# L0 feed-forward: down projections that write slots in rows, two experts side by side on halves of the array's columns; L2 attention: scores in two pieces, with the mask added to the token columns alone

## The chip, the cores and the metric

The kernel runs on one core of a Trainium2 chip. The metric is device time in microseconds (us) from start to end of one execution. Three timed runs of the kernel before took 2859.95, 2863.31 and 2865.57 us; the median is 2863.31 us. A further execution was profiled; it took 2855.18 us, and its span from the first to the last instruction was 2853.5 us.

The names: TensorE (PE) does matrix products, and its weight loads (PEld) stand apart from the matmuls in a trace; VectorE (DVE) works elementwise and reduces; ScalarE (ACT) does functions and copies; GpSimd (POOL) does elementwise work off PSUM; SyncE (SP) issues DMAs. A matmul keeps one operand in the array (stationary, loaded by a weight load) and streams the other (moving) past it; the result goes to PSUM.

## The reference

Four layers are computed, each a cross-attention and a feed-forward, each added to the residual x of shape (32, 128, 128) with a gate. Two sublayers matter here.

The feed-forward of L0 is a soft mixture of 16 experts with 64 slots each:

```
x   = layernorm(x, norm_g, norm_b);  se = layernorm(slot_embeds) * scale
logits   = einsum("bnd,esd->bnes", x, se)
dispatch = softmax(logits, axis=1);  combine = softmax(logits over all 1024 slots)
slots = einsum("bnd,bnes->besd", x, dispatch)
gate  = gelu(slots @ Wg[e] + bg[e]);  up = slots @ Wu[e] + bu[e]      # (64, 256) for each b, e
eout  = (gate * up) @ Wd[e] + bd[e]                                   # (64, 128): rows are slots
y     = einsum("bns,bso->bno", combine, eout)                         # sum over 1024 slots
```

The attention of L2 joins 77 context keys and 128 token keys for each of 16 heads of width 8, and masks the tokens that lie ahead:

```
k, v = split(concat(mem, x) @ Wkv);  dots = q k^T * scale      # 128 queries x 205 keys
dots = where(j > i + mem_len, -inf, dots);  out = softmax(dots) v
```

The mask touches none of the first 77 columns.

## The kernel before

Each sublayer is a block of five programs, one per engine, written in order and joined by semaphores. Nothing is reordered by a scheduler: what stands next in an engine's program runs next, once its wait is met. A barrier stands between sublayers.

`l0_ffn` runs 8 turns of 4 batches ("lanes"). In a turn PE transposes the normalised x of the four lanes (L555), makes the logits (L559), transposes and applies the dispatch weights, makes the logits the other way round and transposes the combine weights (L565 to L581). Then comes the expert loop: for expert e, `gate_up(e)` (L594) streams the slots of all four lanes, 256 columns, past Wg and Wu; ACT applies gelu (L652); DVE multiplies the two into `hh` (`hidden`, L768); `down(e)` (L603) keeps `wd` in the array and streams `hh` past it. So the result of `down` has features in partitions and slots in columns, and DVE adds the bias, one value for each partition, while it moves it to `sl_all` (`outputs`, L775). `down(e)` comes one expert after `gate_up(e)`. After expert 15 PE turns the results back into rows of slots with 32 transposes (L614), ACT copies them to SBUF (L656), and the combination over the 1024 slots follows, 8 matmuls for each lane (L620). DVE adds that to the residual (L795) and signals `free`; the next turn's transposes wait for it. `hh`, gate, up and the outputs each have two buffers. The norms of the next turn are spread over the loop on DVE. All weights come in by DMA on SP's queue ahead of the first turn (L541), and PE waits for all of them.

`l2_attention` runs through 32 batches, each with 4 score units (2 sets of heads x 2 halves). In a unit, `scores(b, u)`, PE first writes the causal mask into two PSUM banks with a bf16 matmul against the identity (L1314, 410 columns: two heads of 205 keys), then adds the products of queries and keys (L1318), two 32-row strips of the array at once. DVE takes the maximum (L1598), and the next unit's mask waits for that, as there is one buffer. PE's other work of the batch stands between the units: L1341 and L1353 (scores the other way round, for ACT's exponentials), L1370 (times v, on four 32-column strips), projections and transposes. POOL cuts off the future in the exponentials (L1557), and L1370 waits for that; in one batch of four POOL also does the next norms (L1495, L1501) and adds a bias (L1509) before its cut.

`l0_attention` is not changed, but it has one matmul whose form matters below: L289, 64 output columns in each of two halves of the array, 128 moving columns.

A float32 matmul of the program is two weight loads and two matmuls in the trace, a bf16 one is one of each; the text says "instructions" for those of the trace.

Of the kernel before, what the change touches and what calls it, by code (L numbers as in the profile page):

```python
# [23 lines left out]
SC = 77  # L24
# [448 lines left out]
def l0_ffn(nc, ctx, m, io):  # L473
# [14 lines left out]
                   "sl_ps sl l_ps l_max l_neg c ct_ps ct gu_ps gelu h eo_ps eot eoe_ps eo y_ps yr yg free")  # L488
# [6 lines left out]

    with ExitStack() as mem:
# [4 lines left out]
        bg, bu, bd = sb("bg", [128, E, 2]), sb("bu", [128, E, 2]), sb("bd", [D, E])  # L501
# [10 lines left out]
        hh = [sb(f"hh{k}", [128, 2, LANES * SE]) for k in range(2)]  # L512
# [13 lines left out]
        eo_ps = [ps[2 * k + 1][:, 0, 0:LANES * SE] for k in range(2)]  # L526
# [6 lines left out]
        def _(sp):  # L533
# [6 lines left out]
            for dst, src in ((wg[:], io.Wg), (wu[:], io.Wu), (wd[:], io.Wd), (bg[:], io.bg), (bu[:], io.bu), (bd[:], io.bd)):  # L540
                sp.dma_start(dst, src).then_inc(s.w, 16)  # L541

        @block.tensor
        def _(pe):
# [5 lines left out]
            pe.wait_ge(s.w, 96)  # L550
            with pe.Fori(0, TURNS) as t:
                for l in range(LANES):
                    pe.wait_ge(s.xs, nth(t, l))
                    pe.wait_ge(s.free, nth(t, l))
                    pe.transpose(ps[l][:, 0, 0:S], lane[l].xs[:], m.ident[:]).then_inc(s.xst_ps, 1)  # L555
                for l in range(LANES):
                    pe.wait_ge(s.xst, nth(t, l))
                    for c in range(NC):
                        mm = pe.matmul(ps[l][:, c // 4, c % 4 * S:c % 4 * S + S], set_[:, c, :], lane[l].xst[:],  # L559
                                       start=True, stop=True)  # L560
# [51 lines left out]
                for l in range(LANES):  # L612
                    for c in range(NC):
                        mm = pe.transpose(ps[l][:, c // 4, c % 4 * 128:c % 4 * 128 + 128],  # L614
                                          lane[l].sl[:, 128 * c:128 * c + 128], m.ident[:])
                    mm.then_inc(s.eoe_ps, 1)
                for l in range(LANES):
                    pe.wait_ge(s.eo, nth(t, l))
                    for c in range(NC):
                        mm = pe.matmul(ps[l][:, 0, 0:D], lane[l].t[:, c, :], lane[l].d[:, 128 * c:128 * c + 128],  # L620
                                       start=(c == 0), stop=(c == NC - 1))
                    mm.then_inc(s.y_ps, 1)

        @block.scalar
        def _(act):
            with act.Fori(0, TURNS) as t:
# [27 lines left out]
                for l in range(LANES):  # L654
                    act.wait_ge(s.eoe_ps, nth(t, l))
                    act.copy(lane[l].d, flat(ps[l])).then_inc(s.eo, 1)  # L656
# [18 lines left out]
        def _(dve):  # L675
# [68 lines left out]
            def turn(t, ahead):  # L744
# [17 lines left out]
                def hidden(e):  # L762
                    k = e % 2
                    dve.wait_ge(s.gelu, nth_e(t, e))
                    if e >= 2:
                        dve.wait_ge(s.eo_ps, nth_e(t, e - 2))
                    for c in range(2):
                        mul = dve.scalar_tensor_tensor(hh[k][:, c, :], up_ps[k][:, c, :], bu[:, e, c:c + 1],  # L768
# [2076 lines left out]
```

## Time and profile before

| | |
|---|---|
| median of three runs | 2863.31 us (2859.95 to 2865.57) |
| the profiled execution | 2855.18 us, span 2853.5 us |
| mean granted TensorE clock | 0.924 of full speed |
| PE busy | 2407.6 us (84%), 18499 instructions |
| PE weight loads busy | 1675.2 us (59%) |
| DVE busy | 1594.0 us (56%) |
| ACT busy | 1271.1 us (45%) |
| POOL busy | 609.0 us (21%) |

How to read it: a busy share is an average over stages. PE counts as busy while a matmul is on its way through the array, and matmuls overlap, so 84% is not 84% of what PE could do. What the change does to the time is read from the two stages that it touches: the L0 feed-forward, from 535.5 us to the first matmul of the next sublayer at 1303.7 us, and the L2 attention, whose score units run from 1771.0 to 2211.1 us. In a timeline the start-to-start distance of PE's rows says what a matmul costs in a stream; the duration also holds the way through the array.

### The profile page before, as it was taken

How to read it: one execution, taken by the hardware profiler on the slowest of the kernel's cores; microseconds unless marked ns; L12 is line 12 of the kernel's file. 1: busy time of each engine (PE TensorE's matmuls, PEld its weight loads, DVE VectorE, ACT ScalarE, POOL GpSimd, SP SyncE). 2: the span in 40 equal slices, each digit the busy share in tenths (PEclk: the TensorE clock that was granted, in tenths of full speed). 3: DMA queues.
4: the chain of work that ended last, by engine and by line, in shares of the span. 5: the costliest groups of instructions: out<-in, count | busy, mean ns of one | idle time of the engine just before them, and what ended most of it. 6: DMA issues, size and time to landing. Idle time of an engine off the chain costs nothing. (4 is left out here: it accounts for less than half of the span.)

```text
span 2853.5 us, 48446 instructions
## 1 busy us (share of the span) xinstructions
PE 2407.6 (84%) x18499; PEld 1675.2 (59%) x18574; DVE 1594.0 (56%) x4423; ACT 1271.1 (45%) x2498; POOL 609.0 (21%) x756
## 2 busy tenths in 40 slices
PE   5999999599989989997899998999999456888361
PEld 2777777477777777876566664455555223655341
DVE  4999999554454544545666664444444573454401
ACT  3667666255544554454433231333333473444130
POOL 2444444100000000003200003222221234120414
PEclk9999999799999999999999999999999556999586
DMA  2000000200000000001000000000000002000122
GB/s 82 4 2 3 3 3 1 99 1 0 0 0 0 0 0 0 0 0 45 1 1 0 0 1 11 2 2 1 2 2 2 1 0 67 2 2 2 45 62 70
DMA packets 33210, 36.94 MB, mean 13 GB/s; under 512 B 5136, under 2 KB 27056, under 8 KB 32432
## 3 DMA queue, kind: packets, MB, share of 16 engines
q1 hardware_dynamic: 25344, 22.08, 2.4%
q10 hardware_dynamic: 5680, 8.75, 1.0%
q0 software_dynamic: 2048, 4.20, 0.5%
q8 instruction: 96, 1.57, 0.2%
q14 instruction: 42, 0.34, 0.0%
HBM read 26.62 MB, written 8.39 MB: 12 GB/s over the span
## 5 line engine op out<-in xcount | busy, mean ns | idle before, releaser
L146 POOL TENSOR_TENSOR f_rstd<-f_var,minus_half 128x1 f32<-128x1 f32 (+1 forms) x136 | 79.8, 604 | 985.4 <-DVE f_var L128 805.9
L1598 DVE TENSOR_REDUCE a_low<-a_s 128x4 f32<-128x820 f32 x128 | 129.4, 1011 | 230.4 <-PE a_s L1318 230.4
L768 DVE SCALAR_TENSOR_TENSOR f_hh<-f_ps,f_bu,f_hg 128x256 f32<-128x256 f32 x256 | 111.3, 479 | 166.6 <-ACT f_hg L652 166.6
L652 ACT ACTIVATE f_hg<-f_ps,f_bg 128x256 f32<-128x256 f32 x256 | 106.7, 470 | 207.0 <-PE f_ps L594 206.9
L1067 ACT ACTIVATE f_silu<-f_up 128x512 f32<-128x512 f32 x128 | 76.4, 597 | 227.4 <-PE f_up L1015 227.4
L1143 DVE TENSOR_TENSOR f_hid<-f_silu,f_up 128x512 f32<-128x512 f32 x128 | 87.9, 687 | 108.2 <-ACT f_silu L1067 106.2
L603 PE MATMUL f_ps<-f_hh,f_wd 128*128 128x256 f32 x512 | 133.1, 382 | 16.3 <-DVE f_hh L768 16.3
L1024 PEld LDWEIGHTS f_y<-f1w_w,f_hid 128*128 128x128 f32 x1024 | 123.1, 192 | 26.8 <-issue 26.8
L594 PE MATMUL f_ps<-f_sl_all,f_wg 128*128 128x256 f32 x512 | 133.1, 382 | 5.8 <-ACT f_t_all L648 5.8
L1014 PE MATMUL f_up<-f_xt,f1w_w 128*128 128x512 f32 x256 | 133.4, 603 | 2.9 <-DVE f_hid L1143 2.8
L1015 PE MATMUL f_up<-f_xt,f1w_w 128*128 128x512 f32 x256 | 131.5, 595 | 0.0
L594 PE MATMUL f_ps<-f_sl_all,f_wu 128*128 128x256 f32 x512 | 131.4, 379 | 0.0
L1557 POOL TENSOR_SCALAR_AFFINE_SELECT a_ptx<-a_ptx 128x1024 f32<-128x1024 f32 x64 | 68.3, 1091 | 269.3 <-ACT a_ptx L1451 269.3
L1318 PE MATMUL a_s<-a_km,a_qt 32*128 32x410 f32 x512 | 125.6, 567 | 0.0
L1024 PE MATMUL f_y<-f1w_w,f_hid 128*128 128x128 f32 x1024 | 123.4, 275 | 0.0
L603 PEld LDWEIGHTS f_ps<-f_hh,f_wd 128*128 128x128 f32 x512 | 96.1, 190 | 35.0 <-DVE f_hh L768 22.8
L1451 ACT ACTIVATE a_ptc<-a_t 77x1024 f32<-77x1024 f32 x64 | 61.7, 1014 | 106.4 <-PE a_t L1341 106.4
L594 PEld LDWEIGHTS f_ps<-f_sl_all,f_wg 128*128 128x128 f32 x512 | 96.1, 190 | 21.8 <-ACT f_t_all L648 9.5
L2052 DVE TENSOR_REDUCE a_low<-a_s 128x8 f32<-128x616 f32 x64 | 51.0, 797 | 101.9 <-PE a_s L1778 101.9
L594 PEld LDWEIGHTS f_ps<-f_sl_all,f_wu 128*128 128x128 f32 x512 | 97.4, 190 | 13.1
L146 POOL TENSOR_TENSOR a_rstd<-a_var,minus_half 128x1 f32<-128x1 f32 x64 | 35.3, 551 | 314.6 <-DVE a_var L114 314.5
L633 ACT ACTIVATE f_t_all<-f_ps,f_tneg 128x128 f32<-128x128 f32 x256 | 89.4, 455 | 25.2 <-DVE f_tneg L750 25.2
(450 smaller groups left out, 5965.6 us busy)
## 6 DMA issues: line engine op xcount, KB each, us to landing
f1w_w<-in_L_ffn_W ACTq DMA_DIRECT2D x3, 1024.0 KB, 7.1
f_wg<-in_L_ffn_Wg SPq DMA_DIRECT2D x1, 2048.0 KB, 9.2
f_wu<-in_L_ffn_Wu SPq DMA_DIRECT2D x1, 2048.0 KB, 13.6
f3w_w<-in_L_ffn_w ACTq DMA_DIRECT2D x1, 2048.0 KB, 8.0
f_rows_in<-f_zeros SPq DMA_DIRECT2D x4, 512.0 KB, 4.0
f_rows<-f_rows_in SPq DMA_DIRECT2D x8, 256.0 KB, 4.5
f_rows_out<-f_rows SPq DMA_DIRECT2D x8, 256.0 KB, 2.3
out_x<-x_res SPq DMA_DIRECT2D x1, 2048.0 KB, 8.7
```

Of the source, the lines that this page charges most:

```text
L146: pool.tensor_tensor(out, in_, m.minus_half[0:in_.shape[0], 0:n], ALU.pow).then_inc(done, 1)
L594: mm = pe.matmul(out[:, c, :], w[:, e, 128 * c:128 * c + 128], rhs, start=True, stop=True)
L603: mm = pe.matmul(eo_ps[k], wd[:, e, c, :], hh[k][:, c, :], start=(c == 0), stop=(c == 1))
L633: ex = act.activation(lane[l].t[:, c, :], ps[l][:, c // 4, c % 4 * S:c % 4 * S + S], ACT.Exp, bias=lane[l].tneg[:, c:c + 1], accum_out=lan ...
L652: ge = act.activation(hg[e % 2][:, c, :], gate_ps[e % 2][:, c, :], ACT.Gelu, bias=bg[:, e, c:c + 1])
L768: mul = dve.scalar_tensor_tensor(hh[k][:, c, :], up_ps[k][:, c, :], bu[:, e, c:c + 1], hg[k][:, c, :], ALU.add, ALU.mult)
L1014: pe.matmul(up[:, 2 * k, :], w1[:, e, c, :], xt[parity][:], start=True, stop=True)
L1015: pe.matmul(up[:, 2 * k + 1, :], w2[:, e, c, :], xt[parity][:], start=True, stop=True).then_inc(s.up_ps, 1)
L1024: mm = pe.matmul(yps[:, e % 2, D * l:D * l + D], hid[(e * FC + c) % NH][:, S * l:S * l + S], w3[:, e, c, :], start=(c == 0), stop=(c == FC ...
L1143: dve.tensor_tensor(hid[(e * FC + c) % NH][:], silu[c][:], up[:, 2 * c + 1, :], ALU.mult).then_inc(s.h, 1)
L1318: mm = pe.matmul(s_ps[:, k, 0:2 * SK], qt[n % 2][row, st, l, :], km[n % 2][row, l, st, :, :], start=False, stop=True)
L1598: dve.tensor_reduce(low_g, s_ps[:, :, 0:2 * SK].rearrange("p g (j n) -> p g j n", j=PAIR), AX.X, ALU.max, negate=True).then_inc(s.mx, 1)
```

## The change

In `l0_ffn`, `down` takes a pair of experts p (2p and 2p+1) and swaps the operands: `hh` of one lane, 64 slots, is the stationary operand, and `wd`, 128 columns, streams past. Expert 2p goes to the lower 64 columns of the array and 2p+1 to the upper 64, so the result has slots in partitions, in the layout that the combination reads. The transposes, ACT's copies and their semaphores go. DVE adds the bias as rows (`bd` is now loaded spread over the partitions, with two DMAs instead of one) and writes the rows of four lanes with one operation for each pair. `hh` has four buffers instead of two. `down(p)` comes after `gate_up` of the next two experts. The combination is cut in parts and laid around the last `down`; its results go to other PSUM banks, and the next turn's wait for `free` moves from the transposes of x to the logits.

In `l2_attention`, the mask matmul covers the token columns alone (256 instead of 410), and the score product is issued in two parts, first the context columns (154), then the token columns (256). The name that the change carries speaks of merged units; there are four units for each batch, as before.

```diff
-        bg, bu, bd = sb("bg", [128, E, 2]), sb("bu", [128, E, 2]), sb("bd", [D, E])
+        bg, bu, bd = sb("bg", [128, E, 2]), sb("bu", [128, E, 2]), sb("bd", [128, NC, D])
...
-        hh = [sb(f"hh{k}", [128, 2, LANES * SE]) for k in range(2)]
+        hh = [sb(f"hh{k}", [128, 2, LANES * SE]) for k in range(4)]
...
-        eo_ps = [ps[2 * k + 1][:, 0, 0:LANES * SE] for k in range(2)]
+        eo_ps = [ps[2 * k + 1][:, 0, :].rearrange("p (b n) -> p b n", n=D) for k in range(2)]
+        y_ps = [ps[b][:, 1, 0:D] for b in (1, 3, 0, 2)]
...
+            for half in range(2):
+                sp.dma_start(bd[64 * half:64 * half + 64], io.bd.rearrange("(p two) d -> two p d", two=2)[half]
+                             .partition_broadcast(64)).then_inc(s.w, 16)
...
                 for l in range(LANES):
                     pe.wait_ge(s.xs, nth(t, l))
-                    pe.wait_ge(s.free, nth(t, l))
                     pe.transpose(ps[l][:, 0, 0:S], lane[l].xs[:], m.ident[:]).then_inc(s.xst_ps, 1)
                 for l in range(LANES):
                     pe.wait_ge(s.xst, nth(t, l))
+                    pe.wait_ge(s.free, nth(t, (2, 0, 3, 1)[l]))
...
-                def down(e):
-                    k = e % 2
-                    pe.wait_ge(s.h, nth_e(t, e))
-                    if e >= 2:
-                        pe.wait_ge(s.eot, nth_e(t, e - 2))
-                    for c in range(2):
-                        mm = pe.matmul(eo_ps[k], wd[:, e, c, :], hh[k][:, c, :], start=(c == 0), stop=(c == 1))
+                def down(p):
+                    k = p % 2
+                    pe.wait_ge(s.h, nth_e(t, 2 * p + 1))
+                    if p >= 2:
+                        pe.wait_ge(s.eot, nth_p(t, p - 2))
+                    for l in range(LANES):
+                        for c in range(2):
+                            for half in range(2):
+                                e = 2 * p + half
+                                mm = pe.matmul(eo_ps[k][64 * half:64 * half + 64, l, :],
+                                               hh[e % 4][:, c, SE * l:SE * l + SE], wd[:, e, c, :],
+                                               start=(c == 0), stop=(c == 1))
                     mm.then_inc(s.eo_ps, 1)
+                def combine(l, first, last):
+                    for p in range(first, last):
+                        pe.wait_ge(s.eot, nth_p(t, p))
+                        mm = pe.matmul(y_ps[l], lane[l].t[:, p, :], lane[l].d[:, 128 * p:128 * p + 128],
+                                       start=(p == 0), stop=(p == NC - 1))
...
                 gate_up(0)
-                for e in range(E):
-                    if e + 1 < E:
-                        gate_up(e + 1)
-                    down(e)
-                pe.wait_ge(s.eot, nth_e(t, E - 1))
...
+                gate_up(1)
+                for p in range(NC - 1):
+                    gate_up(2 * p + 2)
+                    gate_up(2 * p + 3)
+                    down(p)
+                combine(0, 0, NC - 2)
+                down(NC - 1)
+                combine(1, 0, NC - 1)
+                combine(0, NC - 2, NC)
+                combine(1, NC - 1, NC)
+                combine(2, 0, NC)
+                combine(3, 0, NC)
...
-                def outputs(e):
-                    k = e % 2
-                    dve.wait_ge(s.eo_ps, nth_e(t, e))
-                    dve.tensor_scalar(sl_all[:, :, SE * e:SE * e + SE], eo_ps[k].rearrange("p (b n) -> p b n", n=SE),
-                                      bd[:, e:e + 1], None, ALU.add).then_inc(s.eot, 1)
+                def outputs(p):
+                    dve.wait_ge(s.eo_ps, nth_p(t, p))
+                    dve.tensor_tensor(d_all[:, :, 128 * p:128 * p + 128], eo_ps[p % 2],
+                                      bd[:, p, :].unsqueeze(1).broadcast_to([128, LANES, D]), ALU.add).then_inc(s.eot, 1)
...
+                out = [s_ps[:, k, 0:2 * SK].rearrange("p (j n) -> p j n", n=SK) for k in range(2)]
                 for k in range(2):
-                    pe.matmul(s_ps[:, k, 0:2 * SK], m.identb[:], m.causal[:].unsqueeze(1).broadcast_to([S, PAIR, SK]),
+                    pe.matmul(out[k][:, :, SC:SK], m.identb[:], m.causal[:, SC:SK].unsqueeze(1).broadcast_to([S, PAIR, S]),
                               start=True, stop=False)
-                for k in range(2):
-                    row = slice(32 * (2 * half + k), 32 * (2 * half + k) + 32)
-                    mm = pe.matmul(s_ps[:, k, 0:2 * SK], qt[n % 2][row, st, l, :], km[n % 2][row, l, st, :, :],
-                                   start=False, stop=True)
+                for part, last in ((slice(0, SC), False), (slice(SC, SK), True)):
+                    for k in range(2):
+                        row = slice(32 * (2 * half + k), 32 * (2 * half + k) + 32)
+                        mm = pe.matmul(out[k][:, :, part], qt[n % 2][row, st, l, :], km[n % 2][row, l, st, :, part],
+                                       start=False, stop=last)
```

The end of a turn of `l0_ffn` on PE stands in the program before as follows; L603 is one expert's `down`, L614 the transposes, L620 the combination, and REGISTER_ALU works out the count for a wait.

```order
L594 MATMUL f_ps<-f_sl_all,f_wg 128x256 x2
L594 MATMUL f_ps<-f_sl_all,f_wu 128x256 x2
L599 REGISTER_ALU
L603 MATMUL f_ps<-f_hh,f_wd 128x256 x2
L599 REGISTER_ALU
L603 MATMUL f_ps<-f_hh,f_wd 128x256 x2
L614 MATMUL f_ps<-ident,f_sl_all 128x128 x32
L620 MATMUL f_ps<-f_d_all,f_t_all 128x128 x32
```

In the changed program the same place reads so; L613 is `down` of a pair, L621 the combination.

```order
L613 MATMUL f_ps<-f_wd,f_hh 64x128 x16
L621 MATMUL f_ps<-f_d_all,f_t_all 128x128 x5
L620 REGISTER_ALU
L621 MATMUL f_ps<-f_d_all,f_t_all 128x128
L606 REGISTER_ALU
L613 MATMUL f_ps<-f_wd,f_hh 64x128 x16
L621 MATMUL f_ps<-f_d_all,f_t_all 128x128 x6
L620 REGISTER_ALU
L621 MATMUL f_ps<-f_d_all,f_t_all 128x128 x2
L620 REGISTER_ALU
L621 MATMUL f_ps<-f_d_all,f_t_all 128x128 x18
```

Between the last `gate_up` and the last `down` there are now the `down` of the pair before and six of the combination's matmuls; the other 26 follow the last `down`, and no transposes are left.

In `l2_attention` a stretch of PE's program with two score units reads before:

```order
L1314 MATMUL a_s<-causal,identb 128x410 x2
L1318 MATMUL a_s<-a_km,a_qt 128x410 x2
L1252 MATMUL a_front<-ident,a_xn 128x128 x4
L1314 MATMUL a_s<-causal,identb 128x410 x2
L1318 MATMUL a_s<-a_km,a_qt 128x410 x2
L1325 MATMUL a_front<-maskneg,identb 128x512 x2
```

and after (L1329 is the mask, L1334 the scores):

```order
L1329 MATMUL a_s<-causal,identb 128x2x128 x2
L1334 MATMUL a_s<-a_km,a_qt 128x2x77 x2
L1334 MATMUL a_s<-a_km,a_qt 128x2x128 x2
L1266 MATMUL a_front<-ident,a_xn 128x128 x4
L1329 MATMUL a_s<-causal,identb 128x2x128 x2
L1334 MATMUL a_s<-a_km,a_qt 128x2x77 x2
L1334 MATMUL a_s<-a_km,a_qt 128x2x128 x2
L1341 MATMUL a_front<-maskneg,identb 128x512 x2
```

The units stand where they stood; each has two more score matmuls, and its mask is 154 columns narrower.

## Rows read from the trace of the kernel before

**Rows 1.** Busy time of each engine in the two stages that the change touches
```profile
552.00:1300.00 748.00, 677.11 (x3623) 552.04 (x3621) 356.67 (x971) 382.80 (x1007) 29.35 (x56) 0.97 0.01 3
1765.00:2230.00 465.00, 429.12 (x5370) 236.01 (x5401) 208.28 (x365) 164.07 (x232) 113.43 (x137) 0.97 0.01 2
```

**Rows 2.** Timeline of PE, end of a turn (start us, us, line, count, [idle before])
```profile
729.82 1.03 PE L594 MATMUL f_ps<-f_sl_all,f_wu 128*128 128x256 f32 x4
730.68 1.03 PE L603 MATMUL f_ps<-f_hh,f_wd 128*128 128x256 f32 x4
732.68 1.13 PE L603 MATMUL f_ps<-f_hh,f_wd 128*128 128x256 f32 x4 [0.97 <-DVE f_hh L768]
734.39 3.71 PE L614 MATMUL f_ps<-ident,f_sl_all 128*128 128x128 f32 x32 [0.58 <-DVE f_sl_all L775]
737.94 7.31 PE L620 MATMUL f_ps<-f_d_all,f_t_all 128*128 128x128 f32 x64
745.08 0.49 PE L555 MATMUL f_ps<-ident,f_xs 128*128 128x128 f32 x3
745.96 0.30 PE L555 MATMUL f_ps<-ident,f_xs 128*128 128x128 f32 x1 [0.38 <-DVE x_res L795]
746.10 1.17 PE L559 MATMUL f_ps<-f_xst,f 128*128 128x128 f32 x9
```

**Rows 3.** Timeline of PE, the first wait of an expert loop
```profile
786.64 1.13 PE L603 MATMUL f_ps<-f_hh,f_wd 128*128 128x256 f32 x4 [1.07 <-DVE f_hh L768]
```

**Rows 4.** Timeline of PE in the L0 attention, around a product on column halves
```profile
309.24 0.70 PE L255 MATMUL a_ps<-ident,a_kn 77*128 77x77 f32 x8
309.87 1.09 PE L289 MATMUL a_ps<-a_sq,a_v 77*64 77x128 f32 x16
310.89 1.51 PE L223 MATMUL a_ps<-wv,a_ct 128*77 128x512 f32 x3
```

**Rows 5.** Single instructions of one line: duration ns min/median/max, first and last start
```profile
L620 PE MATMUL f_ps<-f_d_all,f_t_all x512: 274/275/276, 645.6 to 1298.9; 128*128 128x128 f32 x171
L1314 PE MATMUL a_s<-causal,identb x256: 337/338/548, 1771.1 to 2210.4; 128*128 128x410 bf16 x128
L1325 PE MATMUL a_front<-maskneg,identb x32: 379/379/634, 1783.0 to 2212.6; 128*128 128x512 bf16 x32
```

**Rows 6.** Timeline of PE, the product with v in the L2 attention (four strips)
```profile
1845.03 0.62 PE L1370 MATMUL a_tail<-a_ptx,a_vx 128*32 128x128 f32 x16
```

**Rows 7.** Timeline of the L2 attention around a score unit, and POOL's chain
```profile
1849.27 0.52 PE L1314 MATMUL a_s<-causal,identb 128*128 128x410 bf16 x2
1849.72 0.96 PE L1318 MATMUL a_s<-a_km,a_qt 32*128 32x410 f32 x4
...
1850.61 1.12 PE L1264 MATMUL a_front<-a_xt,a_wk 128*128 128x512 f32 x2
1850.64 0.17 DVE L1577 TENSOR_SCALAR a_var<-a_mv 128x4 f32<-128x4 f32 x1
1850.72 1.01 DVE L1598 TENSOR_REDUCE a_low<-a_s 128x4 f32<-128x820 f32 x1
...
1856.76 2.14 POOL L1557 TENSOR_SCALAR_AFFINE_SELECT a_ptx<-a_ptx 128x1024 f32<-128x1024 f32 x2
...
1859.01 0.43 PE L1370 MATMUL a_tail<-a_ptc,a_vc 128*32 128x128 f32 x8 [1.25 <-issue]
```

**Rows 8.** Who waited for whom, 1800 to 2200 us (total us, times, longest)
```profile
PE a_tail L1370 <- issue: 6.3, 5, 1.3
```

**Rows 9.** The costliest groups: a DVE operation on 512 columns with PSUM
```profile
L1143 DVE TENSOR_TENSOR f_hid<-f_silu,f_up 128x512 f32<-128x512 f32 x128 | 87.9, 687 | 108.2 <-ACT f_silu L1067 106.2
```

**Rows 10.** Timeline of PE, its first use after the weights
```profile
559.08 1.24 PE L555 MATMUL f_ps<-ident,f_xs 128*128 128x128 f32 x4 [5.70 <-DMA f_bd<-in_L_ffn_bd]
```

**Rows 11.** DMA issues of the L0 feed-forward: count, KB, us to landing
```profile
f_d_all<-in_L_ffn_slot_embeds SPq DMA_DIRECT2D x1, 512.0 KB, 4.1
...
f_bd<-in_L_ffn_bd SPq DMA_DIRECT2D x1, 8.0 KB, 2.9
```

More of the change, by code:

```diff
@@ L494, in nth_e, with nth_p @@
         return turn * E + e + 1
+    def nth_p(turn, p):
+        return turn * NC + p + 1
     with ExitStack() as mem:
@@ L549, in _ @@
             pe.wait_ge(s.set, 1)
-            pe.wait_ge(s.w, 96)
+            pe.wait_ge(s.w, 112)
             with pe.Fori(0, TURNS) as t:
@@ new lines, in combine @@
+                def combine(l, first, last):
[3 more added lines that the diff above has]
+                                       start=(p == 0), stop=(p == NC - 1))
+                    if last == NC:
+                        mm.then_inc(s.y_ps, 1)
+                gate_up(0)
+                gate_up(1)
[3 more added lines that the diff above has]
+                    down(p)
@@ L653, in _ @@
                     ge.then_inc(s.gelu, 1)
-                for l in range(LANES):
-                    act.wait_ge(s.eoe_ps, nth(t, l))
-                    act.copy(lane[l].d, flat(ps[l])).then_inc(s.eo, 1)
         @block.gpsimd
@@ L764, in hidden @@
                     dve.wait_ge(s.gelu, nth_e(t, e))
-                    if e >= 2:
-                        dve.wait_ge(s.eo_ps, nth_e(t, e - 2))
+                    if e >= 4:
+                        dve.wait_ge(s.eo_ps, nth_p(t, (e - 4) // 2))
                     for c in range(2):
-                        mul = dve.scalar_tensor_tensor(hh[k][:, c, :], up_ps[k][:, c, :], bu[:, e, c:c + 1],
+                        mul = dve.scalar_tensor_tensor(hh[e % 4][:, c, :], up_ps[k][:, c, :], bu[:, e, c:c + 1],
                                                        hg[k][:, c, :], ALU.add, ALU.mult)
                     mul.then_inc(s.h, 1)
-                def outputs(e):
-                    k = e % 2
-                    dve.wait_ge(s.eo_ps, nth_e(t, e))
-                    dve.tensor_scalar(sl_all[:, :, SE * e:SE * e + SE], eo_ps[k].rearrange("p (b n) -> p b n", n=SE),
-                                      bd[:, e:e + 1], None, ALU.add).then_inc(s.eot, 1)
-                hidden(0)
-                for e in range(E):
-                    if e + 1 < E:
-                        hidden(e + 1)
-                    outputs(e)
-                    if ahead and e % 2 and e // 2 < len(norms):
-                        norms[e // 2](t + 1)
+                def outputs(p):
+                    dve.wait_ge(s.eo_ps, nth_p(t, p))
+                    dve.tensor_tensor(d_all[:, :, 128 * p:128 * p + 128], eo_ps[p % 2],
+                                      bd[:, p, :].unsqueeze(1).broadcast_to([128, LANES, D]), ALU.add).then_inc(s.eot, 1)
+                hidden(0)
+                hidden(1)
+                for p in range(NC):
+                    if p + 1 < NC:
+                        hidden(2 * p + 2)
+                        hidden(2 * p + 3)
+                    outputs(p)
+                    if ahead and p < len(norms):
+                        norms[p](t + 1)
                 for l in range(LANES):
@@ L794, in turn @@
                     dve.wait_ge(s.y_ps, nth(t, l))
-                    dve.scalar_tensor_tensor(xb, ps[l][:, 0, 0:D], lane[l].cg[:], xb, ALU.mult, ALU.add).then_inc(s.free, 1)
+                    dve.scalar_tensor_tensor(xb, y_ps[l], lane[l].cg[:], xb, ALU.mult, ALU.add).then_inc(s.free, 1)
             for l in range(LANES):
```

15 lines of the change are left out of this document (2 added, 13 removed), and 2 rows, old and new, of the table HOST_LAYOUT.

## The prediction

> **What bounds the kernel now.** I read the busy time of the two stages first, then PE's timeline in each, then who waits for whom. In the L0 feed-forward PE is busy for 677 of 748 us and the next engine, ACT, for 383; in the L2 attention it is 429 of 465 against DVE's 208 [rows 1]. So both stages go by PE, and a change counts by what it takes off PE's stream or puts on it. In that stream an instruction of 256 float32 columns costs 0.215 us (four from 729.82 to 730.68), one of 128 columns 0.1116 us (64 from 737.94 to 745.08) [rows 2]. A single 128-column instruction lasts 0.275 us [rows 5]; of that 0.163 us is the way through the array, which the next one overlaps. That 0.163 is taken off wherever I need the end of a stream.
>
> **L0 feed-forward, what goes.** At the end of each turn PE goes through the last two `down`, two waits for DVE and 32 transposes, from 730.68 to 737.94, 7.26 us [rows 2]. The two `down` themselves are 8 instructions of 0.215, 1.73 us. The other 5.53 us go: 3.55 of transposes (734.39 to 737.94) and some 2 us of waiting. The wait for h(15) doesn't come back, if something else fills it: h(15) is there 2.00 us after the last `gate_up` ends (730.68 to 732.68 [rows 2]), and in the changed order a `down` of 2.09 us (below) and six of the combination's matmuls, 12 x 0.11 = 1.34 us, come first. The last `outputs` has the seven matmuls of lane 1 as cover, 1.56 us. DVE's addition for a pair covers 512 columns; the nearest row is 0.687 us [rows 9], plus 0.163 of drain: it fits. ACT's four copies lay beside PE and count for nothing either way.
>
> At the start of a loop PE now waits for h(0) ahead of `gate_up(2)` instead of ahead of `down(0)`, 1.07 us either way [rows 3]. Inside the loop PE's pair is 4 x 1.72/2 + 2.09 = 5.5 us (two `gate_up` of 8 instructions, one `down`), while ACT's and DVE's work of a pair is under half of that by their shares in [rows 1]; `gate_up(2p+2)` needs h(2p), which has had a `gate_up` and a `down`, 3.8 us, for the 2.0 us that it takes. I see no new wait there.
>
> The wait for `free` moves behind the transposes of x: the 0.38 us ahead of the fourth one [rows 2] goes. The logits still need ACT's copy of the first lane, so of the 1.02 us from 745.08 to 746.10 about 0.7 stay; I take 0.30 as gain, with 0 and 0.38 as ends.
>
> **L0 feed-forward, what comes.** A pair's `down` is 16 matmuls of 128 columns, 32 instructions, against 8 instructions of 256 before: in single file that would be twice the time. L289 has this form, 64 output columns in alternating halves, 128 moving columns. Its 16 instructions take 1.09 us [rows 4]; in single file they would take 16 x 0.1116 + 0.163 = 1.95, two abreast 8 x 0.11 + 0.163 = 1.04. So the halves run abreast, a round of two every 0.11 us, and 0.05 us of the first weight load shows. L289 has 77 rows; that a full 128 rows don't hinder it is seen at L1370, where 16 instructions on four strips take 0.62 us [rows 6].
>
> What the change of form costs shows at both ends of L289. L255 ends its stream at 309.24 + 0.70 - 0.163 = 309.78 and L289 starts at 309.87; L289's stream ends at 309.87 + 1.09 - 0.163 = 310.80 and L223 starts at 310.89 [rows 4]. That is 0.09 us with nothing in the array, both ways. After such a gap the first weight load is not hidden: four instructions take 1.13 instead of 1.03 us [rows 2], so 0.10.
>
> The Trainium skill says of this, in TensorEngine Tiling (Array Packing), Key Properties, that changing the tiling mode, not just the tile, drains TensorE. It speaks against this change, as each pair goes into column tiling and out again; the trace agrees, with the 0.09 us of [rows 4].
>
> A pair is thus 0.09 + 0.05 + 16 x 0.11 + 0.09 + 0.10 = 2.09 us, against 1.72 for the two `down` before: 0.37 more. The lower bound is 0 (rounds alone, 1.76); the upper is single file, treated as a rival.
>
> Per turn: -5.53 + 8 x 0.37 - 0.30 = -2.87 us. Eight turns: -23.0, and 0.3 back as the last turn has no next one: -22.7 us.
>
> Once, at the start, PE waits for the last weight DMA, `bd` [rows 10]. It was 8 KB and landed 2.9 us after its issue; now it is two DMAs of together 512 KB in rows of 512 bytes. The nearest row is `slot_embeds`, 512 KB in such rows, 4.1 us [rows 11]. That makes 1.2 us, and with the second issue I take +1.5 us (ends 0 and 3). L0 sum: -21.2 us.
>
> **L2 attention.** The mask loses 154 of 410 columns. Between 512 and 410 bf16 columns lie 379 - 338 = 41 ns [rows 5], 0.40 ns a column, so 62 ns for each of two instructions, 0.124 us a unit. The scores stream the same 410 columns in two pieces. A float32 column costs (0.215 - 0.1116)/128 = 0.81 ns, which leaves 0.008 us per instruction that isn't columns; the two strips run abreast, so two more rounds cost 0.016 us. The weights are loaded again for the second piece. Their cover, 154 columns or 0.125 us, is longer than the 0.11 us under which L1370 hides four loads [rows 6]; I cost them at nothing, and at 0.05 a round (L289's first load) if that cover fails. The number of changes of form stays. So a unit gains 0.108 us: from the mask's start at 1849.27 to the next work at 1850.61 [rows 7] 1.34 becomes 1.23.
>
> Does PE keep it? DVE's maximum starts at 1850.72, right as the scores are out [rows 7], so where PE waits for a maximum the ring from PE to DVE and back gets shorter by the same 0.108. Not so for POOL: in one batch of four its norms, which start from the variance at 1850.64, stand ahead of its cut; the cut ends at 1858.90 (1856.76 + 2.14), and L1370 waits 1.25 us until then [rows 7]. That occurs five times in the 400 us read [rows 8]; each time the three units in between give their gain back, 5 x 3 x 0.108 = 1.6 us. 128 units x 0.108 = 13.8, less 1.6: about -12 us (ends: 0, if other chains turn out as tight as POOL's, and -16, with nothing lost).
>
> **Sum.** -21.2 - 12 = -33 us. On the profiled execution's own 2855.2 that is 2822; that execution is 8 us under the median of the timed runs, and the same difference on 2863.3 gives 2830 us.
>
> **Rivals.**
> 1. The halves take turns (slower). If a round of the pair is two streams in sequence, because two full `wd` streams or the weight loads of one half hold up the other, a pair takes 32 x 0.11 instead of 16 x 0.11, 1.76 us more, 64 times: +113, so 2943 us. The point from which the change is a loss: 33 us over 64 pairs, 0.5 us a pair, a round of 0.14 instead of 0.11. For it speaks only that both halves read all 128 rows of different operands here; against it L289 and L1370 [rows 4, 6]. The Trainium skill's TensorE: Matmul & The Clock Gate, The mechanism, has it that weight loads overlap matmuls in flight only where the row group differs, and the halves share theirs; the 1.09 us of L289, which also shares its rows, disagrees.
> 2. L2 gives all back. The shorter units only lengthen waits for POOL, ACT or DVE: 2830 + 12 = 2842 us. For it: L1370's waits. Against: PE's own stream fills 429 of 465 us there, and DVE's maxima wait for PE.
> 3. The change of form costs more in the loop than around L289: if at each entry the loads of both halves showed whole, 0.2 us more a pair, 64 x 0.2 = 13: 2843 us.
> 4. The new order does not cover h(15) or the last `outputs`: up to 2 us a turn come back, 16 us: 2846 us. The times above leave 1.4 us of room, so it is unlikely.
>
> **How the numbers follow.** The forecast has 0.72; rival 1 0.04, rival 2 0.09, rival 3 0.08, rival 4 0.04, and 0.03 stay for what I haven't thought of, half of it a gain beyond 2819. The forecast's own range is 2822 to 2838 (the ends of the DMA, of `free` and of L2's losses, and the spread of the runs before, 6 us). The range for 8 in 10 reaches over rivals 2 and 3: 2818 to 2847. What a measurement of this kernel tells from no change is about 0.2%, 5.7 us; all cases but the first are gains beyond that: faster 0.94, same 0.02, slower 0.04.
>
> **What would show it.** In the profile after: 16 rounds of a pair's 32 instructions within 1.8 to 1.95 us, gaps of about 0.09 us on both sides; no row between the last `down` and the combination; a turn that is 2.9 us shorter; 1.2 us from mask to next work in a score unit, and a longer wait at L1370's place once in four batches. Rounds of 0.2 us, a `down` that waits for DVE within the loop, or a score unit that is as long as before would make the prediction wrong.

## The result, and the profile after

The changed kernel takes 2835.66 us (median of four runs, 2831.68 to 2842.34) against 2861.69 us before: a ratio of 0.991, with a 95% interval of 0.9887 to 0.9932, or 26 us less. The forecast was 2830, between 2818 and 2847; as a gain it was 33 us, so by gain the miss is 7 us. The profiled execution has a span of 2829.9 us against 2853.5, 23.6 us less, where the working had 33.

Over all lots (runs measured together) the kernel before ran either at 2855 to 2861 us with a mean granted clock of 0.922 to 0.925 or at 2863 to 2869 us with 0.918 to 0.920, where the clock is on record, so totals of different lots are comparable to some 8 us only, and what is smaller is read from a trace or within one lot.

The two stages after, in the columns of [rows 1]:

```profile
552.00:1282.00 730.00, 669.82 (x4904) 536.76 (x4904) 350.73 (x914) 352.52 (x975) 29.38 (x56) 0.97 0.01 5
1748.00:2206.00 458.00, 422.50 (x5914) 273.88 (x5912) 207.74 (x365) 163.67 (x231) 112.88 (x137) 0.96 0.01 2
```

PE still fills both. It has more instructions, as each `down` is cut finer, and fewer busy microseconds.

PE's timeline at the end of a turn, which answers [rows 2]:

```profile
731.31 1.03 PE L601 MATMUL f_ps<-f_sl_all,f_wu 128*128 128x256 f32 x4
732.27 1.97 PE L613 MATMUL f_ps<-f_wd,f_hh 128*64 128x128 f32 x32
734.17 1.60 PE L621 MATMUL f_ps<-f_d_all,f_t_all 128*128 128x128 f32 x12
735.70 1.97 PE L613 MATMUL f_ps<-f_wd,f_hh 128*64 128x128 f32 x32
737.60 6.07 PE L621 MATMUL f_ps<-f_d_all,f_t_all 128*128 128x128 f32 x52
743.51 0.60 PE L561 MATMUL f_ps<-ident,f_xs 128*128 128x128 f32 x4
744.13 2.05 PE L566 MATMUL f_ps<-f_xst,f 128*128 128x128 f32 x16
```

No row says what ended an idle time: both waits for DVE and the 32 transposes of [rows 2] are gone. A pair's 32 instructions last 1.97 us with the way through the array, 1.97 - 0.163 = 1.80 as a stream, and from 732.27 to the next row are 1.90: a gap of 0.10. From the last pair's end on, 52 instructions of the combination, the transposes of x and the logits follow with 0.63 us from L561 to L566, where [rows 2] has 1.02.

PE's first use after the weights, and the bias DMAs, which answer [rows 10, 11]:

```profile
563.04 1.11 PE L561 MATMUL f_ps<-ident,f_xs 128*128 128x128 f32 x4 [7.22 <-DMA f_bd<-in_L_ffn_bd]
...
f_bd<-in_L_ffn_bd SPq DMA_DIRECT2D x2, 256.0 KB, 4.2
```

A score unit in L2, and the wait for POOL's cut, which answer [rows 7, 8]:

```profile
1832.95 0.40 PE L1329 MATMUL a_s<-causal,identb 128*128 128x256 bf16 x2
...
1833.28 0.97 PE L1334 MATMUL a_s<-a_km,a_qt 32*128 32x154 f32 x8
...
1834.17 0.44 PE L1393 MATMUL a_tail<-ident,a_ou 128*128 128x128 f32 x2
...
PE a_tail L1386 <- issue: 7.6, 5, 1.5
```

From the mask's start to the next work are 1.22 us (1.34 in [rows 7]); the wait at the mix still comes five times, with 7.6 us instead of 6.3.

So each piece looks as forecast, and yet 9 us are missing. Where they are, by PE's marks in the two traces (after less before, us; the first score is the first mask matmul, a mix is a product with v, L1386 after, and the next stage is L2's feed-forward):

| stretch | before | after | difference |
|---|---|---|---|
| start to the last matmul of the L0 attention (unchanged code) | 531.88 | 534.30 | +2.42 |
| from there to the first transpose of x (bias DMA) | 27.20 | 28.74 | +1.54 |
| from there to L1's first matmul (eight turns) | 744.63 | 722.05 | -22.58 |
| L1, to the first score of L2 (unchanged code) | 467.39 | 468.39 | +1.00 |
| L2: first score to first mix | 31.88 | 36.29 | +4.41 |
| L2: first mix to last unit | 407.44 | 399.44 | -8.00 |
| L2: last unit to the next stage | 23.51 | 21.02 | -2.49 |
| the rest (unchanged code) | 619.48 | 619.66 | +0.18 |

L0 gave 21.0 of the forecast 21.2. L2 gave 6.1 instead of 12, with 4.4 us lost in its first batches, and unchanged code took 3.6 more. L2's first 40 us, before and after (columns as in [rows 1]; the last but two is the granted clock):

```profile
1771.10:1811.10 40.00, 35.05 (x285) 15.40 (x286) 18.27 (x32) 10.81 (x13) 14.60 (x21) 0.79 0.00 1
1753.50:1793.50 40.00, 35.31 (x278) 20.29 (x277) 15.02 (x26) 8.66 (x10) 12.46 (x19) 0.62 0.00 1
```

A mean of 0.62 of 2.4 GHz is mostly time at 1.2 GHz; before, 0.79, it was less than half. The theory that the experiments test: the L2 part is worth its 12 us at an equal clock, and stretches at 1.2 GHz, which follow PE's waits, took part of it in this pair of traces. The rivals: the narrower mask itself makes PE less busy and so brings the low clock; or other engines take the gain back.

### The profile page after: what moved, and what is told of

Its sections match the earlier page's. It is cut to its first block and busy times, and to the rows that moved or that the text cites. A ratio compares the mean times of both kernels' runs of the same rounds, so it can differ in the third digit from the quotient of the medians.

```text
span 2829.9 us, 52002 instructions
## 1 busy us (share of the span) xinstructions
PE 2407.5 (85%) x20366; PEld 1701.0 (60%) x20366; DVE 1586.5 (56%) x4359; ACT 1241.2 (44%) x2466; POOL 609.8 (22%) x756
## 5 line engine op out<-in xcount | busy, mean ns | idle before, releaser
L601 PE MATMUL f_ps<-f_sl_all,f_wg 128*128 128x256 f32 x512 | 138.9, 394 | 14.3 <-DVE f_hh L781 8.6
L1038 PEld LDWEIGHTS f_y<-f1w_w,f_hid 128*128 128x128 f32 x1024 | 123.1, 192 | 26.8 <-issue 26.8
L1334 PE MATMUL a_s<-a_km,a_qt 32*128 32x154 f32 (+1 forms) x1024 | 128.7, 369 | 0.0
L613 PE MATMUL f_ps<-f_wd,f_hh 128*64 128x128 f32 x2048 | 125.9, 276 | 0.0
L613 PEld LDWEIGHTS f_ps<-f_wd,f_hh 128*64 128x64 f32 x2048 | 110.5, 137 | 19.5 <-issue 18.6
```

The lines of the kernel that those rows point to most:

```text
L601: mm = pe.matmul(out[:, c, :], w[:, e, 128 * c:128 * c + 128], rhs, start=True, stop=True)
L613: mm = pe.matmul(eo_ps[k][64 * half:64 * half + 64, l, :], hh[e % 4][:, c, SE * l:SE * l + SE], wd[:, e, c, :], start=(c == 0), stop=(c == 1))
L1038: mm = pe.matmul(yps[:, e % 2, D * l:D * l + D], hid[(e * FC + c) % NH][:, S * l:S * l + S], w3[:, e, c, :], start=(c == 0), stop=(c == FC ...
L1334: mm = pe.matmul(out[k][:, :, part], qt[n % 2][row, st, l, :], km[n % 2][row, l, st, :, part], start=False, stop=last)
```

## The experiments

**The halves in sequence.** Does the pair's 1.80 us rest on two streams abreast?

```
                     for half in range(2):
                         for l in range(LANES):
                             for c in range(2):     # was: l, c, half
```

> The changed kernel with the two halves of the columns no longer alternating in a pair's down projections: the 16 instructions of the one half first, then the 16 of the other; the same 32 instructions. Theory A (the gain rests on two streams running abreast, and they do so only if the instructions of the two halves alternate): a pair takes 32 x 0.11 = 3.5 us instead of 1.80, 64 x 1.73 = 110 us more than the changed kernel, about 2946 us, 83 us slower than the kernel before. Rival (the engine brings the second half forward by itself, or the streams do not run abreast at all and the 1.80 us come from shorter instructions): a pair of 1.8 to 2.0 us and a time within 15 us of the changed kernel.

Measured 2914.18 us in one run, 47 over the median of the kernel before beside it. PE's timeline:

```profile
711.44 3.33 PE L613 MATMUL f_ps<-f_wd,f_hh 128*64 128x128 f32 x32
714.70 1.13 PE L601 MATMUL f_ps<-f_sl_all,f_wg 128*128 128x256 f32 x4
```

The stream is 3.33 - 0.163 = 3.16 us instead of 1.80, 1.36 more, and the turn 100.36 us instead of 89.49: 8 x 1.36. So the gain does rest on alternation, and rival 1 of the prediction is what the change would have been without it. My 3.5 was too much: starts 0.109 us apart run through most of the pair, but around the switch some four instructions of each half run abreast (starts 0.05 apart), so a few instructions of the second half begin before the first half's are through.

The Trainium skill, TensorE: Matmul & The Clock Gate, The mechanism, lets a weight load overlap a running matmul only where the row group differs. Here both halves use all 128 rows, and two loads and two matmuls fit in each 0.109 us of the alternating order; the two differ, and the measurement decides.

**Two pairs back to back.** What does a change of form cost in the loop?

```
-        hh = [... for k in range(4)]         +        hh = [... for k in range(8)]
...
-        gate_up(2p+2), gate_up(2p+3), down(p)
+        gate_up(2q..2q+3), then down(q-2), down(q-1)     # q in steps of 2
...
```

DVE's program follows the same order, four `hidden` and then two `outputs`.

> The changed kernel with the down projections of two pairs back to back (eight buffers for the hidden values instead of four): the array changes between the forms four times a turn instead of eight in each direction. Theory A (a change of form costs 0.096 us of empty array on each side plus a first weight load that shows, 0.05 and 0.10 us, some 0.34 us for in and out together): 32 changes in and out fewer, 11 us less than the changed kernel. Rival (the gap comes with any change of the moving operand or of the bank, so it stays between the two pairs): nothing gained. Second rival (DVE's and ACT's work no longer keeps up with four feed-forwards in a row): a new wait in each group of two pairs, and no gain or a loss.

Measured 2834.27 us (2832.0 to 2836.92), the changed kernel beside it 2835.37 (2833.85 to 2842.74): nothing gained. The timeline of a group:

```profile
710.40 1.13 PE L601 MATMUL f_ps<-f_sl_all,f_wg 128*128 128x256 f32 x4
711.37 1.03 PE L601 MATMUL f_ps<-f_sl_all,f_wu 128*128 128x256 f32 x4
712.23 1.03 PE L601 MATMUL f_ps<-f_sl_all,f_wg 128*128 128x256 f32 x4
713.10 1.03 PE L601 MATMUL f_ps<-f_sl_all,f_wu 128*128 128x256 f32 x4
714.23 1.13 PE L601 MATMUL f_ps<-f_sl_all,f_wg 128*128 128x256 f32 x4
...
717.89 3.71 PE L613 MATMUL f_ps<-f_wd,f_hh 128*64 128x128 f32 x64
721.53 1.13 PE L601 MATMUL f_ps<-f_sl_all,f_wg 128*128 128x256 f32 x4
...
714.23 0.73 PEld L601 LDWEIGHTS f_ps<-f_sl_all,f_wg 128*128 128x128 f32 x4 [0.51 <-DVE f_hh L782]
```

The two pairs in one run take 3.71 - 0.163 = 3.55 us against 2 x 1.80, with no gap in between, so one change in and out less is what the group saves: about 0.35 us. But from 713.10 to 714.23 are 1.13 instead of 0.87: the third `gate_up` needs the PSUM of the first, which DVE releases with h. That is the 2.00 us chain of the prediction, which one `gate_up` of 1.72 doesn't cover: 0.27 short, and behind a wait the first load shows for another 0.10. Saved and lost cancel: a group takes 721.53 - 710.40 = 11.13 us, two of the changed kernel's pairs 2 x 5.55 = 11.10 (one pair's L613 starts at 788.47 there, the next at 794.02). The second rival was right. The `down` between the `gate_up`s was cover for DVE.

**The wait for the biases later.**

```
-            pe.wait_ge(s.w, 112)            # before the turns
+                pe.wait_ge(s.w, 112)        # ahead of the first gate_up
```

> The changed kernel with PE's wait for the last weight transfers, the biases among them, put behind the routing part of the first turn, just ahead of the first feed-forward. Theory A (the transfer of 512 KB is on the path between the L0 attention and the first turn, where it cost 2.0 us more than the 8 KB before, and some 5.4 us from its issue to PE's start altogether): up to 5.4 us less than the changed kernel, 2 us at the least. Rival (something else holds PE's first transposes there, the tokens gathered into slots or ACT's copies): within 1 us of the changed kernel, with the gap in PE's stream as long as before, ended by another engine.

Measured 2832.72 us (2830.98 to 2834.06): 2.7 less than the changed kernel beside it.

```profile
559.42 1.11 PE L560 MATMUL f_ps<-ident,f_xs 128*128 128x128 f32 x4 [1.63 <-DVE f L755]
```

From the attention's last matmul to these transposes are 23.13 us instead of 28.74 and 28.33 in the two traces of the changed kernel: 5.2 to 5.6 gone, as expected. In this trace 2.1 to 2.3 us of them were lost again up to the first `gate_up`; the granted clock was 0.52 from 555 to 565 us and 0.83 from 575 to 585. The step itself is confirmed: that DMA held PE for those 5 us, and what is left of the wait, 1.63 us, is for DVE.

**Each part alone.** First L0's:

```
-   pe.matmul(out[k][:, :, SC:SK], m.identb[:], m.causal[:, SC:SK]..., start=True, stop=False)
-   for part, last in ((slice(0, SC), False), (slice(SC, SK), True)):
+   pe.matmul(s_ps[:, k, 0:2 * SK], m.identb[:], m.causal[:]..., start=True, stop=False)
...
```

> The changed kernel with the L2 scores as they were before: the L0 feed-forward's change alone. Theory A: eight turns that are 2.84 us shorter, some 2 us given back to the larger load of the biases, so 20 to 22 us less than before, 2841 us. Rival (part of the gain of 26 to 27 us in the whole change comes from elsewhere, the L0 part is given back in the attention that follows): 15 us or less. If theory A holds and the L2 part is worth its 12, this kernel lies 12 us above the changed one; if L2 is worth 6 in the middle of the runs, 6 us above.

Measured 2844.97 us (2842.1 to 2850.67), ratio 0.9922 (0.9909 to 0.9936) to 2866.73 before: 21.8 less. That is the forecast for L0, but not by its own trace, the longest run, where the feed-forward with the way to it took 755.7 us, 16 less than before. It lies 9.6 us above the changed kernel's later median, between the 6 and the 12 of the expectation. Then L2's, the reverse edit on the kernel before:

> The kernel before with the change of the L2 score units alone (narrow mask, scores in two pieces); L0's feed-forward is as before. Theory A (the unit's gain is real and PE keeps it, and what the L2 stage gave in the changed kernel, 6.1 us for a forecast of 12, was cut by stretches of lower granted clock that are not of the change's making): a unit from mask to maximum 0.12 us shorter than before, the four-batch period 1.5 us shorter at full clock, and 9 to 13 us less than before, at about 2851 us; when the stretch of 1.2 GHz at the stage's start lasts as long as in the changed kernel, 6 us less, 2856. Rival B (the narrower mask itself brings the lower clock, as PE has less to do in the waiting batches at the stage's start): the granted clock comes to 1.00 about 4 us later, counted from the first score, than in the kernel before, in this run too, and the gain is 5 to 7 us in all rounds. Rival C (other engines take the gain back): the steady period as long as before, and no more than 2 us gained.

Measured 2850.04 us (2849.34 to 2854.77), ratio 0.9943 (0.9929 to 0.9957): 16.7 less. That is more than either number expected. The two parts add to 38.5 us, where the whole change gave 25 to 26, so these totals are too large and don't settle a size. The nine runs of before beside them had a granted clock of 0.918 to 0.920; the one run of L2 alone with such a clock, 0.919, lies 12.0 below them, and the other four had 0.923. By the traces, from the first score to the next stage, the new units gain 4.0 us on the old L0 (458.8 against 462.8) and 13.3 on the new one (456.7 against 470.0). So the stage has to be read together with its clock. L2's first 40 us with the old units on the new L0:

```profile
1759.30:1799.30 40.00, 35.71 (x232) 15.51 (x232) 15.01 (x26) 7.99 (x9) 12.46 (x19) 0.57 0.00 1
```

That is lower than 0.62, without the narrow mask. First score to first mix took 38.2 us here and 31.9 in the kernel before, both with the old units; with the new ones it took 36.3 in the changed kernel, 37.1 with L2's change alone, 33.1 in the two kernels with two pairs and with the later wait, and 32.1 with the halves in sequence. L2 alone does show the late clock that rival B asks for, but B as a cause falls: long and short stretches come with both forms of the unit.

**The waits filled, at the start.** 30 matmuls whose result nobody reads (the expectations here and below count one too many), in PE's waits of the first two batches:

```
+                    pe.matmul(tail[:], m.identb[:], m.maskneg[:, 0:512], start=True, stop=True)
```

> The changed kernel with extra matmuls of 512 bfloat16 columns, whose result nobody reads, in PE's waits of the first two batches of the L2 attention (17 + 14 of them, some 0.2 us each at 2.4 GHz). Theory A (the stretch of 1.2 GHz at the start of L2 follows PE's waits of 1.3 to 2.2 us there, and it is what keeps 4 us of the L2 gain back): with the waits filled the granted clock stands at 1.00 from the first score units on or some 10 us after, the first mix comes 5 to 8 us earlier after the first score than the 40 us or so it takes in the changed kernel, and the kernel is 4 to 8 us faster than the changed one, about 2829 us. Rival (the low clock comes from elsewhere, so that the extra matmuls just add to PE's stream): no faster, or up to 10 us slower than the changed kernel, with the granted clock as low as before until 36 us into the stage.

Measured 2824.23 us, ratio 0.9855 (0.984 to 0.9871). A second time:

> The kernel with PE's waits filled at the start of L2 alone, once more as the anchor for the other two: 24 to 26 us from the first score to the first mix with the granted clock at 1.00, as in its first trace, and a total 8 to 16 us below the changed kernel's median.

Measured 2826.17 us, ratio 0.9879 (0.986 to 0.9898). The first 40 us, and the last 40:

```profile
1754.70:1794.70 40.00, 38.91 (x457) 22.66 (x462) 21.36 (x36) 12.35 (x16) 14.60 (x21) 1.00 0.00 1
2154.70:2194.70 40.00, 33.82 (x537) 24.41 (x542) 12.96 (x22) 12.97 (x18) 6.40 (x6) 0.85 0.01 2
```

First score to first mix: 25.8 us in both traces, 10.5 less than in the changed kernel and more than the 5 to 8 that were expected. What was filled is this, in the changed kernel (PE's timeline):

```profile
1771.62 0.96 PE L1334 MATMUL a_s<-a_km,a_qt 32*128 32x154 f32 x8
1774.57 1.80 PE L1369 MATMUL a_t<-a_qm,a_km 32*128 32x128 f32 x32 [1.99 <-ACT a_ptc L1467]
1776.31 0.61 PE L1329 MATMUL a_s<-causal,identb 128*128 128x256 bf16 x2
```

After that wait 32 instructions take 1.80 us which take 1.17 at 2.4 GHz. That the low clock there follows the waits is thus shown by taking them away; the Trainium skill, TensorE: Matmul & The Clock Gate, What's actually happening, says the same, that the clock is set by how busy the engine has been.

**Both ends filled, with the old and the new units.** The decisive pair: at an equal clock, only the score units differ.

```
+                if i > 0 and p is None and i + 1 < B:
+                    front_free(("mt", i + 1))
+                    fill(4, front)          # and 24 behind the last unit
...
```

> The changed kernel with L2's score units as they were before the change, and with matmuls whose result nobody reads in PE's waits at both ends of the L2 attention (31 in its first two batches, 4 ahead of a score unit in each of the last four or five, some 20 in the two batches after the last unit). To be read against the next kernel, which differs in the score units alone; the waits are filled in both, so that the granted clock should stand at 1.00 in both stages. Theory A (the new score units are worth the 12 us of the forecast, and the stretches of 1.2 GHz hid part of it in the first pair of traces): from the first score of L2 to the end of its output part this kernel takes 11.5 to 13.5 us longer than the next one, and so it is in the times. Rival (the units are worth the 6 us that the first pair of traces shows): 5 to 7 us.

> The changed kernel with the same filling matmuls at both ends of the L2 attention, with its own score units. Against the kernel that filled only the start: if the 1.2 GHz in the last 60 us of the stage follow PE's waits there (1.08 us ahead of a score unit in each of the last batches, 2.18 and 0.9 us behind the last one), the granted clock stays at 1.00 to the stage's end and 4 to 6 us go, two thirds of it in the two batches behind the last score unit, where the mix took 2.5 and 3.2 us instead of 1.79. If the low clock comes from elsewhere, no gain, or a loss of up to 3 us by the extra matmuls.

Old units: 2832.68 us (2831.96 to 2833.57), ratio 0.9898 (0.9879 to 0.9916). New units: 2819.26 us (2817.39 to 2822.15), ratio 0.9851 (0.9831 to 0.9871). They differ by 13.4 us in the medians. The mask's row, old and new (first and last start stand behind the durations):

```profile
L1332 PE MATMUL a_s<-causal,identb x256: 337/338/348, 1758.4 to 2192.7; 128*128 128x410 bf16 x128
```

```profile
L1333 PE MATMUL a_s<-causal,identb x256: 272/274/286, 1756.5 to 2178.1; 128*128 128x256 bf16 x128
```

434.3 against 421.6 us: 12.7. With the part behind the last unit (19.9 and 19.8) the stage differs by 12.8 us. A longest duration of 348 and 286 ns, where the old units reach 548 before [rows 5] and the new ones 422 in the changed kernel, shows that no unit of either ran at 1.2 GHz. The clock at both ends, old units and then new (between the ends it is 1.00 in both):

```profile
1758.40:1798.40 40.00, 39.53 (x361) 18.00 (x363) 21.44 (x36) 11.40 (x14) 14.62 (x21) 1.00 0.00 1
2158.40:2198.40 40.00, 38.69 (x579) 22.63 (x582) 16.15 (x26) 14.00 (x20) 6.40 (x6) 1.00 0.01 2
...
1756.50:1796.50 40.00, 39.48 (x460) 22.65 (x462) 21.36 (x36) 12.34 (x16) 14.66 (x21) 1.00 0.01 1
2156.50:2196.50 40.00, 36.77 (x591) 24.03 (x590) 13.67 (x26) 13.51 (x20) 6.68 (x9) 1.00 0.01 2
```

Against the kernel filled at the start alone, in the same lot, the end brought 6.9 us (6.5 by the traces), a little over the 4 to 6 expected.

**The same kernels again.** The changed one and the one before, unedited:

> The changed kernel once more, beside the others of this batch: the anchor for them, and a second trace of the same program. If the granted clock at the end of the L0 attention and at the start of L2's score loop is a matter of the single execution, this trace shows other lengths of the stretches at 1.2 GHz than the first one, where the first mix came 36.3 us after the first score; the time from there to the last score, 399.4 us in the first trace, and the L0 feed-forward's turn of 89.5 us come out the same within 0.5%.

> The kernel before once more: a second trace, for the stretches at 1.2 GHz around the L2 attention. If their length is a matter of the execution, the stage from first score to the end of its output part differs from the first trace's 462.8 us by more than 3 us; if each kernel has its own, fixed length, it is 462 to 464 us again.

The changed kernel: 2835.37 us, ratio 0.9916 (0.9902 to 0.993) to 2860.11. The kernel before: 2866.38 us (2858.93 to 2867.5). My expectation of differing stretches failed: L2 from first score to the next stage takes 456.7 us (456.8 in the first trace) and 462.8 (462.8), first score to first mix 36.3 (36.3) and 31.9 (31.9). So the changed kernel repeats its L2 stretches. The kernel before does so up to the first mix; after it the sum agrees and the parts don't (first mix to last unit 408.7 instead of 407.4). In the L0 attention its two traces differ by 3.6 us. Programs with the same L2 code but other edits elsewhere took 449.7, 453.6, 456.7 and 458.8. What sets it was not found.

The second trace showed something else. Its turns, which were all 89.48 to 89.49 in the first, have two of 90.98 and 91.16. A turn of 89.49, and one of 90.98, both 8 to 20 us from their start:

```profile
751.06:755.06 4.00, 1.70 (x8) 1.70 (x9) 3.51 (x6) 4.00 (x25) 0.00 (x0) 0.75 0.00 0
755.06:759.06 4.00, 2.70 (x18) 2.38 (x16) 2.51 (x4) 4.00 (x19) 0.00 (x0) 0.82 0.00 0
759.06:763.06 4.00, 3.59 (x15) 2.16 (x16) 0.35 (x1) 3.29 (x4) 0.00 (x0) 1.00 0.00 0
...
840.55:844.55 4.00, 1.42 (x11) 1.19 (x12) 3.51 (x6) 4.00 (x25) 0.00 (x0) 1.00 0.00 0
844.55:848.55 4.00, 1.85 (x15) 1.38 (x13) 2.51 (x4) 4.00 (x19) 0.00 (x0) 1.00 0.00 0
848.55:852.55 4.00, 3.60 (x11) 2.63 (x12) 0.34 (x1) 2.59 (x3) 0.00 (x0) 0.57 0.00 0
```

Each turn has a wait of PE for DVE (2.9 us, ahead of L572) and a dip to 1.2 GHz near it, which in the second to seventh turns begins 11.7 to 12.5 us from the turn's start in the kernel before, and 10.3 to 17.1 us in this trace. In the usual turn the dip falls where PE waits anyway; in the long one it comes later, on matmuls in a stream, and costs 1.5 us (1.3 to 1.7 in all traces, and once 3.0). Of these turns, 15 of 60 are long in the ten traces with the new feed-forward (without the one in sequence), and none of 18 in the three traces with the old one.

**Together.** The two pairs, the later wait and the filled start, with the edits shown above:

> The changed kernel with the three edits together: two pairs' down projections back to back, the wait for the biases later, and PE's waits at the start of L2 filled with matmuls whose result nobody reads. If the three gains are independent (11 us, 2 to 5 us, and the 10 us or so that the filled waits gave), 23 to 26 us less than the changed kernel beside it; if the earlier arrival at L2 or a longer run of PE only moves the stretches of lower clock elsewhere, less than the filled waits gave alone.

Measured 2822.01 us (2814.63 to 2830.68), ratio 0.9855 (0.9837 to 0.9873): 13 less than the changed kernel, not 23 to 26. The two pairs bring nothing, and 13 is what the other two gave alone, 2.7 and some 10.5. The trace is of the longest run and shows the second theory of the expectation too: L2's later part had 1.2 GHz from 387 us behind the first score, and first mix to last unit took 407.2 us instead of 397.9. The lowest median is that with both ends filled: 2819.26 us, 16 below the changed kernel, with an interval below the changed kernel's. From this kernel and the one filled at the start, ratios 0.9855 in their lots, its 0.9851 doesn't tell it apart; within its own lot it is 6.9 below the latter.

## Why the prediction came out 5.7 us below the result

- **The pair.** 0.309 us from the last start before the form to the first in it, where 0.215 is the stream's distance, and 0.203 on the way out, where it is 0.109: 0.094 each way. With 1.80 for 16 rounds and the first load, and 0.10 for the load behind, that is 2.09, as forecast. Rivals 1 and 3 didn't happen; the one kernel in sequence shows that rival 1 had its place.
- **The turn.** -2.83 (92.32 to 89.49) for -2.87. `free` and the two waits went, and nothing took their place (rival 4). A dip that comes late costs 1.5 us in a quarter of the turns; I didn't have that term.
- **The bias DMA.** +1.54 for +1.5; over all traces 27.0 (three of the small load) against 28.7 (nine of the large one, with the wait where it was), +1.7.
- **L0 in sum.** -21.0 in the first pair of traces for -21.2. That close match is in part luck: the first trace has no long turn. Over the seven traces with this feed-forward unedited, the feed-forward with the way to it took 750.1 to 756.2 us, 753.3 in the mean, against 771.8, 771.9 and 773.4 with the old one: some 19 less, as the late dips take about 2.
- **The score unit.** 1.22 for 1.23. POOL's wait grew by 1.3 us in five batches, for 1.6. At an equal clock the stage gained 12.8 for 12; rival 2 didn't happen.
- **The step that failed** is the L2 term as it stood in the sum: -12, measured -6.1 in the pair of traces. I had priced the work at 2.4 GHz and carried the stage's waits over as they were, though the trace of before already stood at half of that for 17 of the first 40 us (0.79 in the mean, above). Measured against the pair with filled waits, the stretches cost the old kernel 5.1 us up to the first mix (31.9 against 26.8), nothing up to the last unit and 3.6 behind it; the changed one 10.5, 3.7 and 1.2. That is 15.4 against 8.7, 6.7 us more, and 12.8 - 6.7 = 6.1. That stretches at 1.2 GHz follow PE's waits is shown; why they are longer in the changed kernel than before stays open.
- **The second miss** is "the same difference on the median": unchanged code was taken as constant. It took 3.6 us more in the first pair, 2.42 of them in the L0 attention; the kernel before differs by 3.6 at that place between its own two traces. The other way round, the median of before came out 1.6 lower with its fourth run, which hides that much of the miss.

## What to carry to other kernels

Two streams side by side on column halves were worth their change of form here because the instructions of the halves alternated, one by one; written half after half the same 32 instructions lose. Cover counts in both directions: the product put between two others was also the time in which DVE released PSUM, and grouping it away cost what the fewer changes saved. Before a gain of PE's columns is written into a sum, look at the granted clock of the stretch: where PE waits and drops to 1.2 GHz, first fill the waits (some 16 us here, more than the L2 edit), and only then measure small edits, against a kernel whose clock is filled as well.

## What the runs showed of the hardware

- A change between 128 columns and two halves of 64 leaves 0.094 us of empty array each way, and the first load behind it shows for 0.05 (halves) and 0.10 us (full).
- Without alternation about four instructions of each half still overlap at the switch: 3.16 us instead of the 3.5 of a single file.
- At the start of L2 the stretch at 1.2 GHz had the same length in both executions of each of two programs (36.3 us to the first mix, and 31.9), and other lengths after edits that are hundreds of microseconds away (32.1 to 37.1 with the same L2 code). Elsewhere, in the L0 attention and in the turns, two executions of one program differed.
- The same dip of the clock costs nothing or some 1.5 us, depending on whether it meets a wait or a stream.
